# Graph network, one core: layer 3's one-hots turned from the bf16 ranking matrix, and layer 2's first convolution without repeated inverse degrees

## The diff under test

In layer 3 the transposes take the bf16 complement `not_hot` in place of the f32 one-hots, into bf16 PSUM, and ScalarE's copy restores the one-hots as 1 - x. In the first convolution of layer 2 the sums are no longer multiplied by the inverse degrees of their columns, which were loaded repeated over 128 partitions. ScalarE copies the sums as they are; bias and own product go to a PSUM buffer of their own and are copied by ScalarE; VectorE multiplies the product of the sums by the inverse degree of each row and adds the own part; ScalarE applies the ReLU. The second convolution keeps its course, but for the list `stages` of the first, which is replaced.

```diff
--- before.py
+++ after.py
@@ -1454,7 +1454,7 @@
     gather = Gather(nc, z, t, sb, sems, "in", 0, table, D)
     hot = sb("hot", [P, 2, G, W])
     own, late, full = sb("own", [W, 4, G, D]), sb("late", [W, 4, G, D]), sb("full", [W, 2, G, D])
-    inv, mean_t = sb("inv", [P, 4, GN]), sb("mean_t", [P, 2, GN])
+    inv, mean_t = sb("inv", [P, 4, GN]) if last else None, sb("mean_t", [P, 2, GN])
     own_t = sb("own_t", [P, 2, GN])
     ps_sum, ps_own, ps_y = [ps(f"sum{k}") for k in range(2)], ps("own"), [ps(f"y{k}") for k in range(2)]
     made, weighed, summed, mean_sb, turned, turned_sb, product, stored = (sems(n) for n in (
@@ -1476,7 +1476,8 @@
         new, inp = sb("new", [W, 4, G, D]), sb("inp", [W, 4, G, D])
         ps_inp = [ps(f"inp{k}") for k in range(2)]
         joined, kept = sems("inp_made"), sems("inp_kept")
-        mats = ("L2_f_lwT", "L2_f_rwT")
+        own_y, ps_own_y = sb("own_y", [W, 2, G, D]), ps("own_y")
+        own_product, own_kept, mixed = sems("own_product"), sems("own_kept"), sems("mixed")
         bias = 3
     NS = len(ps_sum)
     with nc.Block() as block:
@@ -1488,12 +1489,13 @@
                 load_group(sp, late, dram["sums"][0][0:z.npad, :], late_in, i, c)
                 wait(sp, turned, g - 4 + 1)
                 load_group(sp, own, table, own_in, i, c)
+                if not last:
+                    return
                 wait(sp, mean_sb, g - 4 + 1)
                 sp.dma_start(inv[:, c % 4, :], dram["inv_rows"].rearrange("(g n) -> g n", n=GN)[g].partition_broadcast(P)).then_inc(inv_in[c % 4], 16)
-                if last:
-                    wait(sp, resid, g - 4 + 1)
-                    load_group(sp, xs, dram["x2"], x_in, i, c)
-                    load_group(sp, inp, dram["inp"], x_in, i, c)
+                wait(sp, resid, g - 4 + 1)
+                load_group(sp, xs, dram["x2"], x_in, i, c)
+                load_group(sp, inp, dram["inp"], x_in, i, c)
 
             def store(i, c):
                 g, r = group(i, c), c % 4
@@ -1507,7 +1509,7 @@
                     sp.dma_start(group_rows(dram["h"])[g], new[:, r, :, :]).then_inc(out[r], 16)
                     sp.wait_ge(kept, g + 1)
                     sp.dma_start(group_rows(dram["inp"])[g], inp[:, r, :, :]).then_inc(out[r], 16)
-            steps(sp, [(9 if last else 5, store), (0, load)], 0, z.ng, NRING)
+            steps(sp, [(9 if last else 6, store), (0, load)], 0, z.ng, NRING)
             wait_stores(sp, z, out, 32)
 
         @block.gpsimd
@@ -1538,7 +1540,17 @@
                 dve.wait_ge(inv_in[c % 4], loaded_count(z, i, c, 4))
                 wait(dve, product, g - 2 + 1)
                 dve.tensor_tensor(mean_t[:, c % 2, :], ps_sum[c % NS][:, 0:GN], inv[:, c % 4, :], ALU.mult).then_inc(mean_sb, 1)
-            stages = [(2, place), (2, self_edges), (3, mean)]
+
+            def mix(i, c):
+                g, r = group(i, c), c % 4
+                dve.wait_ge(product, g + 1)
+                dve.wait_ge(own_kept, g + 1)
+                wait(dve, stored, g - 4 + 1)
+                for w in range(G):
+                    ins = dve.scalar_tensor_tensor(new[:, r, w, :], ps_y[c % 2][0:W, w * D:(w + 1) * D], t["inv_in"][:, bass.ds(g * G + w, 1)],
+                                                   own_y[:, c % 2, w, :], ALU.mult, ALU.add)
+                ins.then_inc(mixed, 1)
+            stages = [(4, mix), (2, place), (2, self_edges)]
             if last:
                 def residual(i, c):
                     g, r = group(i, c), c % 4
@@ -1570,7 +1582,7 @@
             def copy_own(i, c):
                 g = group(i, c)
                 act.wait_ge(turned, g + 1)
-                wait(act, product, g - 2 + 1)
+                wait(act, product if last else own_product, g - 2 + 1)
                 act.activation(own_t[:, c % 2, :], ps_own[:, 0:GN], ACT.Copy).then_inc(turned_sb, 1)
             listing = (0, lambda i, c: gather.indices(act, i, c, summed))
             if last:
@@ -1595,14 +1607,27 @@
                         act.activation(heads[:, r, w, :], ps_w[w % 2][0:W, 0:HT], ACT.Copy).then_inc(heads_sb, 1)
                 stages = [listing, (6, normalize), (3, copy_own), (8, copy_heads), (7, copy_new)]
             else:
-                def relu(i, c):
+                def keep_products(i, c):
                     g, r = group(i, c), c % 4
                     wait(act, out[r], uses(i, c, 4) * 32)
                     act.wait_ge(joined, g + 1)
                     act.activation(inp[:, r, :, :].rearrange("p w f -> p (w f)"), ps_inp[c % 2][0:W, :], ACT.Copy).then_inc(kept, 1)
-                    act.wait_ge(product, g + 1)
-                    act.activation(new[:, r, :, :].rearrange("p w f -> p (w f)"), ps_y[c % 2][0:W, :], ACT.Relu).then_inc(stored, 1)
-                stages = [listing, (4, relu), (3, copy_own)]
+                    act.wait_ge(own_product, g + 1)
+                    wait(act, mixed, g - 2 + 1)
+                    act.activation(own_y[:, c % 2, :, :].rearrange("p w f -> p (w f)"), ps_own_y[0:W, :], ACT.Copy).then_inc(own_kept, 1)
+
+                def copy_sum(i, c):
+                    g = group(i, c)
+                    act.wait_ge(summed, g + 1)
+                    wait(act, product, g - 2 + 1)
+                    act.activation(mean_t[:, c % 2, :], ps_sum[c % 2][:, 0:GN], ACT.Copy).then_inc(mean_sb, 1)
+
+                def relu(i, c):
+                    g, r = group(i, c), c % 4
+                    act.wait_ge(mixed, g + 1)
+                    flat = new[:, r, :, :].rearrange("p w f -> p (w f)")
+                    act.activation(flat, flat, ACT.Relu).then_inc(stored, 1)
+                stages = [listing, (3, copy_own), (3, copy_sum), (5, relu), (4, keep_products)]
             steps(act, stages, 0, z.ng, NRING)
 
         @block.tensor
@@ -1635,8 +1660,22 @@
                     for w in range(G):
                         ins = pe.matmul(ps_inp[c % 2][0:W, w * D:(w + 1) * D], own_t[:, c % 2, w * W:(w + 1) * W], wts["L2_fc_wT"][:, :], start=True, stop=True)
                     ins.then_inc(joined, 1)
+                    wait(pe, own_kept, g)
+                    pe.matmul(ps_own_y[0:W, :].rearrange("p (w f) -> p w f", w=G), t["ones"][0:96, 0:W],
+                              t["bias3"][:, bias * D:(bias + 1) * D].unsqueeze(1).to_broadcast([96, G, D]), start=True, stop=False)
+                    for w in range(G):
+                        ins = pe.matmul(ps_own_y[0:W, w * D:(w + 1) * D], own_t[:, c % 2, w * W:(w + 1) * W], wts["L2_f_rwT"][:, :],
+                                        start=False, stop=(w == G - 1))
+                    ins.then_inc(own_product, 1)
+                    pe.wait_ge(mean_sb, g + 1)
+                    wait(pe, mixed, g - 2 + 1)
+                    for w in range(G):
+                        ins = pe.matmul(ps_y[c % 2][0:W, w * D:(w + 1) * D], mean_t[:, c % 2, w * W:(w + 1) * W], wts["L2_f_lwT"][:, :],
+                                        start=True, stop=True)
+                    ins.then_inc(product, 1)
+                    return
                 pe.wait_ge(mean_sb, g + 1)
-                wait(pe, joined if last else stored, g - 2 + 1)
+                wait(pe, joined, g - 2 + 1)
                 parts = [mean_t, own_t]
                 pe.matmul(ps_y[c % 2][0:W, :].rearrange("p (w f) -> p w f", w=G), t["ones"][0:96, 0:W],
                           t["bias3"][:, bias * D:(bias + 1) * D].unsqueeze(1).to_broadcast([96, G, D]), start=True, stop=False)
@@ -1701,6 +1740,7 @@
     own_in, x_in, out, state_out = sems("own_in", 4), sems("x_in", 4), sems("out", 4), sems("state_out", 4)
     SPREAD = 448
     ps_split = ps_mix[1][0:3 * NJ, SPREAD:512].bitcast(BF16)
+    turned16 = ps_turn[0:W, 0:G * P // 2].bitcast(BF16)
     RDEN, TOP, DST = HF, HF + HEADS, HF + 2 * HEADS
     with nc.Block() as block:
         @block.sync
@@ -1849,7 +1889,7 @@
                 g = group(i, c)
                 act.wait_ge(turned, g + 1)
                 wait(act, spread, g - 4 + 1)
-                act.activation(hot_t[:, c % 4, :, :].rearrange("p w e -> p (w e)"), ps_turn[0:W, :], ACT.Copy).then_inc(turned_sb, 1)
+                act.activation(hot_t[:, c % 4, :, :].rearrange("p w e -> p (w e)"), turned16, ACT.Copy, scale=-1.0, bias=1.0).then_inc(turned_sb, 1)
 
             def exponents(i, c):
                 g, r = group(i, c), c % LONG
@@ -1922,10 +1962,10 @@
 
             def turn(i, c):
                 g = group(i, c)
-                pe.wait_ge(made, g + 1)
+                pe.wait_ge(masked, g + 1)
                 wait(pe, turned_sb, g)
                 for w in range(G):
-                    ins = pe.transpose(ps_turn[0:W, w * P:(w + 1) * P], hot[:, c % LONG, w, :], t["ident"][:, :])
+                    ins = pe.transpose(turned16[:, w * P:(w + 1) * P], not_hot[:, c % 2, w, :], ident16[:, :])
                 ins.then_inc(turned, 1)
 
             def turn_split(i, c):
```

## The computation

```python
def _sage_conv(h, src, dst, lw, lb, rw, n_nodes):
    msg = h[src]
    summed = jax.ops.segment_sum(msg, dst, num_segments=n_nodes)
    cnt = jax.ops.segment_sum(jnp.ones_like(dst, dtype=h.dtype), dst, num_segments=n_nodes)
    agg = summed / jnp.maximum(cnt, 1.0)[:, None]
    return agg @ lw.T + lb + h @ rw.T
# layer 2
inp = x @ fc_w.T + fc_b
h = jax.nn.relu(_sage_conv(x, src, dst, f_lw, f_lb, f_rw, n_nodes))
h = _sage_conv(h, src, dst, n_lw, n_lb, n_rw, n_nodes)
return jax.nn.relu(h + inp)
# layer 3 (n = 50000, HEADS, HID = 4, 64)
h = (x @ W).reshape(n, HEADS, HID)
a_src, a_dst = jnp.einsum('nhf,hf->nh', h, att_src), jnp.einsum('nhf,hf->nh', h, att_dst)
e = jax.nn.leaky_relu(a_src[src] + a_dst[dst], 0.2)
m = jax.ops.segment_max(e, dst, num_segments=n)
ex = jnp.exp(e - m[dst])
alpha = ex / jax.ops.segment_sum(ex, dst, num_segments=n)[dst]
agg = jax.ops.segment_sum(h[src] * alpha[:, :, None], dst, num_segments=n)
return jax.nn.relu(agg.reshape(n, HEADS * HID) + bias) @ fc_w + fc_b
```

## Baseline

| | us |
|---|---|
| median of 3 runs | 6403.51 (6400.61 to 6405.34) |
| profiled execution, its own time | 6406.66 |
| its span in the profile | 6404.9 |
| mean granted TensorE clock | 0.931 |

### Profiler output for the unedited kernel

The page is one execution under the profiler, slowest core; times in us unless marked ns, Lnnn a source line. Parts: engine busy times, 40 slices in busy tenths (PEclk is TensorE's granted clock), DMA queues, the critical chain, the costliest instruction groups (busy, mean ns, idle before and its releaser), DMA issues. The chain is left out here.

```text
span 6404.9 us, 142660 instructions
## 1 busy us (share of the span) xinstructions
PE 5367.1 (84%) x33411; PEld 3975.8 (62%) x33411; DVE 4992.1 (78%) x18734; ACT 3670.5 (57%) x10376; POOL 4343.0 (68%) x4092
## 2 busy tenths in 40 slices
PE   4888778359999588888888688869998899999995
PEld 1433333146666376666666588867887677777774
DVE  9998888379999488888888344447887698988895
ACT  4765666237666377777777233336666455555553
POOL 2777777758888478788887477757877455555552
PEclk9999989679999799999999799989999899999997
DMA  5400000059889699999998599979999565655662
GB/s 196 161 1 1 1 1 1 1 158 274 271 271 273 173 237 240 244 246 241 241 242 224 156 260 261 260 203 319 326 325 312 154 179 160 170 163 163 171 169 85
DMA packets 701303, 1206.54 MB, mean 188 GB/s; under 512 B 125814, under 2 KB 358614, under 8 KB 701040
## 3 DMA queue, kind: packets, MB, share of 16 engines
q1 hardware_dynamic: 563536, 934.51, 49.8%
q0 software_dynamic: 137504, 269.36, 16.8%
HBM read 784.62 MB, written 418.94 MB: 188 GB/s over the span
## 5 line engine op out<-in xcount | busy, mean ns | idle before, releaser
L983 POOL TENSOR_TENSOR l_rstd<-l_rstd,pow 112x4 f32<-112x4 f32 x336 | 411.6, 1225 | 543.5 <-DVE l_rstd L978 538.6
L994 ACT ACTIVATE l_new<-l_res,l_shift,l_rstd 112x128 f32<-112x128 f32 x1344 | 553.0, 487 | 261.2 <-DVE l_shift L988 258.7
L1017 POOL DMA_INDIRECT l_rows_in<-heads_rows,l_idx_in x448 | 557.0, 1243 | 130.9 <-issue 125.5
L616 POOL DMA_INDIRECT edges_dst<-carry_r,idx x448 | 441.7, 986 | 245.7 <-issue 244.5
L503 DVE CUSTOM_DVE_ANT_0 junk<-hotw,ps_rank 128x448 f32<-128x448 bf16 x896 | 518.6, 611 | 85.5 <-issue 45.0
L1017 POOL DMA_INDIRECT l_rows_in<-in_x,l_idx_in x448 | 495.1, 1105 | 130.1 <-issue 124.0
L1017 POOL DMA_INDIRECT l_rows_out<-other_rows,l_idx_out x448 | 484.2, 1081 | 136.6 <-issue 127.7
L1017 POOL DMA_INDIRECT l2a_rows_in<-x_rows,l2a_idx_in x448 | 431.5, 963 | 179.5 <-issue 147.0
L1017 POOL DMA_INDIRECT l2b_rows_in<-h_rows,l2b_idx_in x448 | 456.7, 1019 | 132.0 <-issue 126.3
L1017 POOL DMA_INDIRECT l_rows_in<-own_rows,l_idx_in x448 | 457.0, 1020 | 128.9 <-issue 112.3
L616 POOL DMA_INDIRECT edges_src<-carry_r,idx x448 | 441.4, 985 | 136.5 <-issue 136.5
(11 more groups left out here) (456 smaller groups left out, 17241.9 us busy)
## 6 DMA issues: line engine op xcount, KB each, us to landing
state_rows<-l_state SPq DMA_DIRECT2D x112, 469.0 KB, 4.5
heads_rows<-l2b_heads SPq DMA_DIRECT2D x112, 455.0 KB
l_late<-late_dst SPq DMA_DIRECT2D x224, 224.0 KB
x_rows<-l_new SPq DMA_DIRECT2D x224, 224.0 KB
own_rows<-l_tab SPq DMA_DIRECT2D x112, 448.0 KB
other_rows<-l_tab SPq DMA_DIRECT2D x112, 448.0 KB
l_other<-other_rows SPq DMA_DIRECT2D x112, 448.0 KB
l_own<-own_rows SPq DMA_DIRECT2D x112, 448.0 KB
```

Of the source, the lines that this page charges most:

```text
L616: pool.indirect_dma_start(dram["edges"][k], bass.IndirectOffsetOnAxis(ap=idx[:, r, k:k + 1], axis=0), carry[:, r, k, :], None, bounds_chec ...
L983: pool.tensor_tensor(self.rstd[:, b, :], self.rstd[:, b, :], self.t["pow"][0:W, 0:G], ALU.pow).then_inc(self.rstd_ready, 1)
L994: ins = act.activation(out[:, w, :], r[:, w, :], ACT.Identity, scale=self.rstd[:, b, w:w + 1], bias=self.shift[:, b, w:w + 1])
L1017: pool.indirect_dma_start(self.rows[:, r, w, :], None, self.table, bass.IndirectOffsetOnAxis(ap=self.idx[:, r, w:w + 1], axis=0)).then_inc ...
```

## A guess before measuring

The prediction took a ring through ScalarE, VectorE and TensorE to bound layer 2's first convolution. 6404 + 215 for the ring - 10 for layer 3 gave about 6609; it forecast 6612 us, 8 times in 10 between 6545 and 6710.

## Timing with the edit

Slower: a run takes 4.0% more time than it did.

| | before | after |
|---|---|---|
| median, us | 6402.46 (6400.61 to 6405.34, 4 runs) | 6659.22 (6648.73 to 6671.9, 4 runs) |
| ratio after / before | | 1.040, 95% interval 1.0382 to 1.0417 |
| profiled execution: its time, its span | 6406.66, 6404.9 | 6648.73, 6646.7 |

What follows compares the result with a forecast made beforehand.

Steps and rivals of the forecast that it cites:

- an order of stages: Layer 2's first convolution: ScalarE keeps a group's own product only after copying the next group's transposes, and VectorE's mixing waits.
- closed ring: Layer 2's first convolution: each group passes through ScalarE, VectorE and TensorE in turn, costing some 215 us over 112 groups.
- The size of the ring: Layer 2's first convolution: 2.5 us ScalarE, 2.8 VectorE, 1.85 TensorE; with semaphores about 7.3 us a group, 1.9 more.
- the load of inverse degrees: Layer 2's first convolution: the broadcast of 448 inverse degrees to 128 partitions isn't what a group waits for.
- layer 3's gain of 10 us: Layer 3: TensorE's bf16 turn saves 0.17 us a group, 19 us at most, counted as 10 us.
- The new wait for the mask: Layer 3: TensorE's turn waiting for the mask costs nothing, as the turn comes late in TensorE's round.
- The fear for the clock: Layer 2's first convolution: TensorE idles over a third; a falling granted clock would grow the ring's sums, stretching the range upwards.
- The other side: First convolution: ScalarE and VectorE run ahead, no ring closes, 0.3 us less a group, about 6350 us; faster: chance 0.09.
- The large term: Layer 2's first convolution: the ring adds 1.9 us a group, some 215 us over 112 groups.
- the small one: Layer 3: TensorE's shorter bf16 turn takes 10 us off the kernel's time.

## Afterwards

### Why the prediction was right on the whole, and where it missed

**The main cause of the loss is an order of stages, and it was foreseen.** In the first convolution of layer 2 a group went from 5.44 to 7.56 us in the mean, and the stage from 625 to 861 us, 236 of the 242 us by which the two profiled executions differ. ScalarE works through its list of stages in order, and at step s a stage with lag 3 handles group s-3. It copied the transposes and sums of group s-3, which TensorE makes at the end of its step, before it kept the own product of group s-4, which had been made long before. VectorE's mixing waited for that kept product and stood ahead of the one-hots and self edges that TensorE's next sums needed. So every group passed once through a closed ring of five ScalarE passes, three VectorE stages and TensorE's sums and transposes, with no overlap to speak of. When nothing but ScalarE's list was reordered, so that the products were kept first, a group took 5.44 us again and the kernel 6434 us in place of 6659. When nothing but VectorE's list was reordered, with the mixing last, a group took 6.40 us and the kernel 6534 us, as the ring that remains then asks: 2.5 us of ScalarE passes, 2.0 us of products and 1.9 us of sums and transposes. The added passes and copies as such cost nothing that shows: 6434 us is 1.0043 of the kernel before, and layer 3's part of the change alone already makes 1.0039.

The Trainium skill, on the page "TensorE: Matmul & The Clock Gate", section "Architectural detail: the array is 16× 32×32, not 1× 128×128", calls ScalarE and VectorE strict first-in, first-out. The trace agrees: ScalarE sat idle for 5.10 us of a round in front of its copy (3858.36 to 3863.46), and for the last 3.8 us of them the product that it was to keep lay ready (its matmuls end at 3859.62).

**The size of the ring was a little short.** The prediction took 7.3 us for a group, 1.9 more than before and 215 us in all; it was 7.56 us in the mean, 2.1 more and 236 us in all. Its passes and stages had about the durations that were taken (2.5, 2.8 and 1.85 us foreseen; 2.47, 2.71 and 1.92 in the changed kernel's round of 7.66 us from 3855.80). What it had too small were two hand-overs, for which it left 0.15 us: in that round 0.30 us from the end of ScalarE's keeping (3858.27) to VectorE's mixing (3858.57), and 0.26 us from the end of the self edges (3861.28) to TensorE's sums (3861.54), where the same keeping reached TensorE in 0.05 us.

**That the load of inverse degrees was not waited for was right.** DMA engines 0.90 busy looked like a limit. Without the load they were 0.75 busy, and the kernel took 1.0006 of its time (0.9996 to 1.0015). Before the change a group is paced by TensorE's work and its 0.7 us wait for the transposes' copy (526 and 74 us of 600). So the load that the change took away had nothing to pay for the passes that came in.

**The step that failed is layer 3's gain of 10 us.** The prediction held that TensorE's shorter turn of the one-hots would win some of its 19 us at most. The turn did become shorter, by more than the 0.17 us counted: from 0.53 to 0.31 us up to the next operation's start. But layer 3's change alone made the kernel 24 us slower (1.0039, 1.0026 to 1.0051). Rounds of the layer without a fall of the clock kept their 10.8 us, as VectorE is the one that paces them. And TensorE's granted clock fell to 1.2 GHz 34 times in the layer, against 11 before; 25 of the falls came in running work, against one before, and rounds with such a fall took about 12.5 us. Twenty-four more of them at 1.7 us would be some 40 us, an estimate from these rounds; 24 us was measured, and what makes up for the rest isn't shown. Two other reasons can be set aside. The new wait for the mask, put alone into the kernel before, gave 1.0004 (0.9995 to 1.0013), so that part of the prediction held. ScalarE's copy from bf16 PSUM took 580 ns, no more than the 592 ns from f32. Work put back onto TensorE gave the time back instead: with two of the four bf16 transposes repeated, which puts back half of the 0.22 us that the turn had lost, the kernel stood at 1.0009 (0.9998 to 1.0019) and the falls at 25. So the loss goes with the clock's falls, and less work in the turn brings them about at least in part. What in the sequence of matmuls makes the clock fall stays open.

**The fear for the clock was put in the wrong place.** The prediction stretched its range upwards because TensorE would idle for over a third of the first convolution. It idled for 31% of it, and the granted clock stayed at 1.00; it fell in layer 3, where TensorE shows 1161 busy us in 1200.

**The other side did not come.** Had ScalarE and VectorE run ahead, some 6350 us were held possible (0.3 us a group and layer 3's 10 us give 6360). Even with the ring cut the kernel stayed at 1.0043, since nothing in the first convolution had been waiting for what was removed.

**Where luck came in.** The forecast of 6612 us (its terms add up to 6609) was 47 us short of 6659: some 21 us are the ring's size, and 34 us lie between a gain of 10 and a loss of 24 from layer 3's part put alone; the second convolution took 6 us less. The large term had the right mechanism. That the small one had the wrong sign was covered by a range that had been stretched upwards for another reason, and that is luck.

### What to carry to other kernels

When a stage of a software pipeline is split over more engines, write down for each engine the order of its list with the group that each entry works on, and follow one ring until it comes back to its start; an entry that waits for a newer group must not stand ahead of one whose input is old. Sum the ring from durations in the trace and add the hand-overs, read from the same trace (here up to 0.3 us into or out of VectorE). A high share of busy DMA engines is no sign of a limit while no wait names the transfer: here they were 0.90 busy, and less to move gave nothing. And shorter work on an engine that does not pace its stage gains nothing; here it cost 24 us.

### What the runs showed of the hardware that was not expected

- TensorE's granted clock held its full level with gaps of 0.6, 0.8 and 1.0 us in a round of 7.66 us, and fell in stretches where no gap was longer than 0.26 us (round from 5670.00 with layer 3's part alone). The Trainium skill says on the page "TensorE: Matmul & The Clock Gate", section "Part 1: The HAM clock gate", that "the default state is throttled, and activity releases the throttle"; the nine falls at pauses of 2.1 to 5.3 us in the kernel before agree with it. The 25 falls in running work with layer 3's part alone show another thing, a clock that falls while TensorE is nearly always busy. The Trainium skill, on the same page, section "A second HAM failure mode: psum-queue depth-cycling", tells of a clock that swings with frequent short idles between groups of matmuls. The 0.26 us gaps in front of the spreading are of that kind, but TensorE shows only 16 of them there, and in front of 18 of the 25 falls no gap of over 0.1 us stands in the 5.5 us before.
- Repeating two small transposes, 0.11 us more work for a busy TensorE in each of 112 groups, went with a ratio to the kernel before of 1.0009 in place of 1.0039, each measured beside the kernel before on its own chip.
- Handing over from ScalarE took 0.05 us to TensorE and 0.30 us to VectorE in the same round of the changed kernel (from 3858.27 to 3858.32 and to 3858.57).
